# Eight-stage transformer kernel: hardware loops over token blocks written out as straight code

## Chip, cores and metric

The kernel runs on one core of one Trainium2 chip. The metric is the device time of one execution in microseconds (us). The median of several executions is compared.

## What is computed

The input x has 16 sequences of 256 tokens with 128 features, 4096 tokens in all, in fp32. Eight layers follow one another, and each has the same frame:

```
x = x + layernorm(layer(layernorm(x)))
```

The layers are, in order: single-head attention with a mask (called L0a below), a gated feed-forward (L0f), attention with landmarks and an iterative matrix inverse (L1a), a feed-forward with 64 routed experts and 2 shared ones (L1f), 16-head attention with rotary positions (L2a), a feed-forward with 16 routed experts of which 4 are used, and a shared one (L2f), 16-head attention again (L3a), and a four-layer feed-forward (L3f):

```
h = silu(x W1 * s1) * (x W2 * s2)
h = gelu(h H1 * t1);  h = gelu(h H2 * t2)
return h W3 * s3
```

The feed-forward of L0f is `(silu(x Wg) * (x Wu)) Wd`. In L1f and L2f each expert's activation is also multiplied by the token's weight for that expert.

## The kernel before

All of x stays on the chip, in the tile `x_all`. The eight stages run one after another; every engine has a program of its own for each stage, and the engines wait for one another through semaphores with a count.

A feed-forward stage (`ffn_stage`) and the first attention (`attention0`) cut the tokens into eight blocks of 512. In one block of a feed-forward stage, TensorE multiplies for each item k (128 hidden features) into the banks G and U, and C for the expert weights (lines 346, 348, 353). ScalarE applies the activation (line 428), VectorE multiplies (lines 478, 480, 486) into `hidden`, and TensorE sums up into Y (line 362). The work of neighbouring blocks is interleaved: during block n, ScalarE has copied block n-1's Y to `yT` (line 435), TensorE transposes it (line 318), VectorE takes its statistics (lines 181 and 185), GpSimd computes the reciprocal root (lines 190 and 193), VectorE normalises (line 201), and GpSimd adds to x (line 220). The next block's input is prepared in the same way (lines 150, 154, 160, 163, 172, and the transpose in line 310). In L3f the items 4 to 11 are two further layers (line 331).

The order on each engine is the order of the code. The blocks are run by the helper `blocks`. Block 0 and block 7 are written out with constants. Blocks 1 to 6 are three rounds of a hardware loop with two blocks in its body, in which the block number n is an expression of a register. Five stages use it (L0a, L0f, L1f, L2f, L3f) on TensorE, ScalarE, VectorE and GpSimd, and so does the loop of SyncE that stores the result in the last stage. The other three stages are straight code already.

Two helpers tell a number from a register. Where the count is a constant below one, `wait` leaves the wait out. Where the count comes from a register, `wait_apart` puts a semaphore increment behind the wait, so that the wait can't be merged with the next instruction:

```
    eng.wait_ge(sem, count)
    if not isinstance(count, int):
        eng.sem_inc(passed, 1)
```

It stands between the statistics and their aggregation (lines 150 and 154, lines 181 and 185), among other places. ScalarE's tables for its functions are loaded by `ACT_TABLE_LOAD` instructions, which the compiler places: Silu and Gelu in L3f do not share one, nor do Silu and Exp in L1f and L2f.

Of the kernel before, what the change touches and what calls it, by code (L numbers as in the profile page):

```python
# [30 lines left out]
def wait_apart(eng, sem, count, passed):  # L31
# [5 lines that stand above are left out]
# [31 lines left out]
def blocks(eng, count, body):  # L68


    body(0, 0, True, False)
    with eng.Fori(0, (count - 2) // 2) as i:
        body(2 * i + 1, 1, False, False)
        body(2 * i + 2, 0, False, False)
    body(count - 1, (count - 1) % 2, False, True)


class Core:
# [45 lines left out]
class Norms:  # L124
# [80 lines left out]
    def store(self, sp):  # L205

        def block(n):
            wait_apart(sp, self.yn_free, n + 3, self.core.sp_passed)
            at = bass.ds(self.tiles * n, self.tiles)
            sp.dma_start(self.core.out[:, at, :], self.core.x[:, at, :]).then_inc(self.core.stored, 16)  # L210

        count = TILES // self.tiles
        blocks(sp, count, lambda n, s, first, last: block(n))
        sp.wait_ge(self.core.stored, 16 * count)

    def add_to_x(self, pool, n, s):
# [20 lines left out]
def ffn_stage(nc, core, name, items, down, at, weights, prepare=None, router=None, final_bias=None,  # L237
# [6 lines left out]
    with ExitStack() as ctx:  # L244
# [57 lines left out]
        with nc.Block() as block:  # L302
            @block.tensor
            def _(pe):
# [93 lines left out]
                if route:  # L398
                    route.pe_logits(pe, 0, xnT[:, 0, :], xnT_done)
                    if first_expert == 0:  # L400
                        route.pe_transpose(pe, 0)
                blocks(pe, count, body)
                post_transpose(count - 1, (count - 1) % 2)

# [7 lines left out]
            def _(eng):  # L412
# [44 lines left out]
                if route:  # L457
                    route.act_exp(eng, 0)
                    if first_expert == 0:
                        route.act_copy(eng, 0, 0, item_full, 0, down_done, 0)  # L460
                blocks(eng, count, body)

            @block.vector
# [581 lines left out]
def rope_attention(nc, core, name):  # L1045
# [30 lines left out]
    with ExitStack() as ctx:  # L1076
# [34 lines left out]
        with nc.Block() as block:  # L1111
# [142 lines left out]
            def _(sp):  # L1254
# [36 lines left out]
                def program():  # L1291
                    for step, n in SP_ORDER:
                        if step[0] == "store":
                            store(n)
                        elif step[0] == "load":
                            load(n, step[1])
                        else:
                            if step[1] == 0 and n == 0:
                                sp.wait_ge(ones_made, 1)
                                for b in range(STACKS):  # L1300
                                    sp.dma_start(stack[b][1][ROWS:ROWS + 3, :, :], ones[:, :, :]).then_inc(ones_loaded, 16)
                            max_rows(n, step[1])
# [937 lines left out]
```

## Time and profile before

| | |
|---|---|
| median of 3 runs | 2455.09 us (2448.37 to 2456.68) |
| the profiled execution's own time | 2453.69 us |
| its span in the profile | 2451.9 us |
| TensorE busy | 2190.4 us, 89% |
| VectorE busy | 1390.8 us, 57% |
| ScalarE busy | 1094.1 us, 45% |
| GpSimd busy | 711.0 us, 29% |

Times inside the profile count from the start of the span. By the first and last instructions of their tiles, the five stages that use the loop run at about 12 to 126 us (L0a), 131 to 222 us (L0f), 820 to 1175 us (L1f), 1475 to 1819 us (L2f) and 2120 to 2452 us (L3f). In the profile PE is TensorE, PEld its weight loads, ACT ScalarE, DVE VectorE, POOL GpSimd and SP SyncE; a q behind an engine's name means that only its sequencer was at work (registers, branches, waits). A bracket at the end of a row is the engine's idle time before the instruction and what ended it; "issue" there means that nothing which the profile shows was waited for.

### The profile page before, as it was taken

What the parts mean: (1) busy time and instruction counts of PE and PEld (TensorE: products, weight loads), DVE (VectorE), ACT (ScalarE), POOL (GpSimd) and SP (SyncE); (2) the same over time, 40 slices, a digit from 0 to 9 for tenths busy, and PEclk for the clock granted to TensorE, in tenths of its full rate; (3) what the DMA queues carried; (4) which work ended last, traced back from release to release, by engine and by line L of the source; (5) the groups of instructions that cost most, each with busy time, mean ns of one, the idle gap of its engine ahead of it and who ended that gap; (6) DMA issues with size and microseconds to landing.
All of it is one profiled execution on the core that took longest, in us unless ns stands there. A gap on an engine that the chain in (4) does not pass through costs nothing. (4 is left out here: it accounts for less than half of the span.)

```text
span 2451.9 us, 49553 instructions
## 1 busy us (share of the span) xinstructions
PE 2190.4 (89%) x18388; PEld 1312.7 (54%) x18404; DVE 1390.8 (57%) x3750; ACT 1094.1 (45%) x1779; POOL 711.0 (29%) x1413
## 2 busy tenths in 40 slices
PE   6676899999998699999599987999978999799998
PEld 4533777777777344444366653444435666444443
DVE  6854455655564545554588856766657888312121
ACT  3422444444454344443277762333315777433332
POOL 2232233333332101010567640101035775301010
PEclk9987899999999799999799998999987999899999
DMA  2001000000000000000433310000014333000000
GB/s 61 0 8 49 2 3 3 3 3 3 3 3 3 14 1 0 0 0 1 117 106 106 103 41 14 1 1 1 0 54 116 104 102 95 2 5 9 4 9 9
DMA packets 55752, 70.74 MB, mean 29 GB/s; under 512 B 8258, under 2 KB 43394, under 8 KB 55010
## 3 DMA queue, kind: packets, MB, share of 16 engines
q1 hardware_dynamic: 54708, 66.68, 9.7%
q8 instruction: 135, 2.21, 0.4%
q0 software_dynamic: 832, 1.21, 0.2%
q14 instruction: 77, 0.63, 0.1%
HBM read 52.88 MB, written 14.68 MB: 28 GB/s over the span
## 5 line engine op out<-in xcount | busy, mean ns | idle before, releaser
L1323 DVE TENSOR_REDUCE L3a_neg_max<-L3a_R 128x4 f32<-128x1024 f32 x128 | 154.6, 1219 | 32.3 <-PE L3a_R L1127 31.7
L1323 DVE TENSOR_REDUCE L2a_neg_max<-L2a_R 128x4 f32<-128x1024 f32 x128 | 154.7, 1220 | 31.3 <-PE L2a_R L1127 30.6
L346 PE MATMUL L1f_G<-L1f_xnT,ffn_weights 128*128 128x512 f32 x320 | 166.3, 606 | 2.7 <-DVE L1f_hidden L486 1.5
L362 PE MATMUL L1f_Y<-L1f_hidden,ffn_weights 128*128 128x512 f32 x320 | 163.4, 597 | 1.1 <-ACT L1f_cwT L582 1.1
L428 ACT ACTIVATE L2f_activated<-L2f_G,zero 128x512 f32<-128x512 f32 (+1 forms) x104 | 71.5, 687 | 198.1 <-PE L2f_C L353 152.0
L486 DVE TENSOR_TENSOR L1f_hidden<-L1f_C,L1f_activated 128x512 f32<-128x512 f32 x128 | 88.5, 691 | 122.8 <-PE L1f_Y L362 61.9
L1214 ACT ACTIVATE L3a_expT<-L3a_R,zero 128x1024 f32<-128x1024 f32 x128 | 140.0, 1112 | 34.5 <-PE L3a_R L1139 34.3
L1214 ACT ACTIVATE L2a_expT<-L2a_R,zero 128x1024 f32<-128x1024 f32 x128 | 140.0, 1112 | 32.8 <-PE L2a_R L1139 32.6
L428 ACT ACTIVATE L1f_activated<-L1f_G,ffn_weights 128x512 f32<-128x512 f32 x128 | 87.8, 687 | 148.4 <-PE L1f_C L353 148.2
L478 DVE SCALAR_TENSOR_TENSOR L3f_hidden<-L3f_U,ffn_weights,L3f_activated 128x512 f32<-128x512 f32 x32 | 23.2, 744 | 222.4 <-ACT L3f_activated L428 222.2
L1540 PE MATMUL L1a_G<-L1a_3R_R_and_4z_u,L1a_R_and_u 64*64 64x72 f32 (+1 forms) x3072 | 114.9, 222 | 10.2 <-DVE L1a_3R_R_and_4z_u L1789 9.3
L1540 PEld LDWEIGHTS L1a_G<-L1a_3R_R_and_4z_u,L1a_R_and_u 64*64 64x64 f32 x3072 | 103.7, 134 | 38.0 <-DVE L1a_3R_R_and_4z_u L1789 21.2
L1786 DVE SCALAR_TENSOR_TENSOR L1a_3R_R_and_4z_u<-L1a_R_and_z,L1a_R_and_u 128x32 f32<-128x32 f32 x192 | 43.9, 229 | 139.2 <-ACT L1a_R_and_u L1683 135.0
L331 PE MATMUL L3f_C<-L3f_hidden,ffn_weights 128*128 128x512 f32 x256 | 120.3, 592 | 0.0
L1540 PE MATMUL L1a_G<-L1a_R_and_z 64*64 64x72 f32 x3072 | 117.2, 226 | 3.0 <-POOL L1a_R_and_z L1926 1.7
L346 PE MATMUL L2f_G<-L2f_xnT,ffn_weights 128*128 128x512 f32 (+1 forms) x208 | 110.1, 611 | 6.0 <-DVE L2f_hidden L486 5.3
L1540 PEld LDWEIGHTS L1a_G<-L1a_R_and_z 64*64 64x64 f32 x3072 | 102.9, 133 | 22.2 <-issue 10.6
L348 PE MATMUL L2f_U<-L2f_xnT,ffn_weights 128*128 128x512 f32 (+1 forms) x208 | 108.9, 606 | 0.0
L362 PE MATMUL L2f_Y<-L2f_hidden,ffn_weights 128*128 128x512 f32 (+1 forms) x208 | 105.6, 602 | 0.4
L1683 ACT ACTIVATE L1a_R_and_z<-L1a_G 128x288 f32<-128x288 f32 x160 | 63.9, 411 | 87.1 <-PE L1a_G L1540 81.5
L346 PEld LDWEIGHTS L1f_G<-L1f_xnT,ffn_weights 128*128 128x128 f32 x320 | 59.3, 191 | 80.1 <-issue 60.2
L480 DVE TENSOR_TENSOR L2f_activated_up<-L2f_U,L2f_activated 128x512 f32<-128x512 f32 x96 | 66.2, 690 | 54.4 <-ACT L2f_activated L428 48.8
(442 smaller groups left out, 4878.7 us busy)
## 6 DMA issues: line engine op xcount, KB each, us to landing
L2a_q_stack<-L2a_scratch SPq DMA_DIRECT2D x32, 288.0 KB
L2a_k_stack<-L2a_scratch SPq DMA_DIRECT2D x96, 96.0 KB
L3a_q_stack<-L3a_scratch SPq DMA_DIRECT2D x32, 288.0 KB
L3a_k_stack<-L3a_scratch SPq DMA_DIRECT2D x96, 96.0 KB
L2a_scratch<-L2a_parts SPq DMA_DIRECT2D x32, 192.0 KB, 3.5
L3a_scratch<-L3a_parts SPq DMA_DIRECT2D x32, 192.0 KB, 3.5
ffn_weights<-in_L1f_w SPq DMA_DIRECT2D x2, 1024.0 KB, 6.8
ffn_weights<-in_L3f_h SPq DMA_DIRECT2D x2, 1024.0 KB, 7.8
```

The costliest lines, as they stand in the source:

```text
L331: ins = pe.matmul(gate_bank(s, k)[:, :], items[k].deep[j][0], hid[:, items[src].buffer, :], start=j == 0, stop=j == 3)
L346: ins = pe.matmul(G[b][0:it.rows, :], it.gate, xnT[:, s, :], start=True, stop=True)
L348: ins = pe.matmul(U[b][0:it.rows, :], it.up, xnT[:, s, :], start=True, stop=True)
L362: ins = pe.matmul(Y[:, :], w, hid[0:items[k].rows, items[k].buffer, :], start=j == 0, stop=j == len(down) - 1 and not more)
L428: eng.activation(out, gate_bank(s, k)[0:it.rows, :], it.func, bias=core.zero[0:it.rows, :] if it.bias is None else it.bias, scale=1.0 if i ...
L480: ins = dve.tensor_tensor(to, U[b][0:it.rows, :], a, ALU.mult)
L486: ins = dve.tensor_tensor(out, C[b][0:it.rows, :], a, ALU.mult)
L1214: eng.activation(P[:, j % 4, :, :, :], chunk[R.slot(step, n)][:, :].rearrange("p (h k t) -> p h k t", h=2, k=tiles), ACT.Exp, bias=core.ze ...
L1323: dve.tensor_reduce(nmax[:, n % 2, c // 4, c % 2, at:at + 4], src, AX.X, ALU.max, negate=True)\
L1540: ins = pe.matmul(gx[g][half(c), q, cols], left[half(c), p, 0:MARKS], right[half(c), p, cols], start=True, stop=True)
L1683: copy = lambda out, src, scale=1.0: eng.activation(out, src, ACT.Copy, scale=scale)
L1786: ins = dve.scalar_tensor_tensor(F[:, unit(g), MARKS:WIDE], X[:, unit(g), MARKS:WIDE], 4.0, S[:, unit(g), MARKS:WIDE], ALU.mult, ALU.add)
```

## The change

`blocks` calls the body eight times with constants. The storing loop of the last stage is written out too.

```diff
@@ -68,11 +68,8 @@
 def blocks(eng, count, body):
 
 
-    body(0, 0, True, False)
-    with eng.Fori(0, (count - 2) // 2) as i:
-        body(2 * i + 1, 1, False, False)
-        body(2 * i + 2, 0, False, False)
-    body(count - 1, (count - 1) % 2, False, True)
+    for n in range(count):
+        body(n, n % 2, n == 0, n == count - 1)
 
 
 class Core:
@@ -210,7 +207,8 @@
             sp.dma_start(self.core.out[:, at, :], self.core.x[:, at, :]).then_inc(self.core.stored, 16)
 
         count = TILES // self.tiles
-        blocks(sp, count, lambda n, s, first, last: block(n))
+        for n in range(count):
+            block(n)
         sp.wait_ge(self.core.stored, 16 * count)
```

Line numbers behind the first edit fall by two or three. The work of each block, its order and all tiles are the same. Three places of the engines' programs show what else moves.

ScalarE in L3f, from the end of one block (the copy into `yT`) to the first activations of the next. L421 and L283 are the waits for the item's matmuls and for a buffer; ISA and REGISTER_ALU are instructions of the sequencer. Before, between the two blocks of the loop's body:

```order
L435 ACTIVATE L3f_yT<-L3f_Y,zero,ffn_weights 128x512
L421 ISA
L283 ISA
L428 ACT_TABLE_LOAD
L428 ACTIVATE L3f_activated<-L3f_G,zero,ffn_weights 128x512
L421 REGISTER_ALU
L283 REGISTER_ALU
L428 ACTIVATE L3f_activated<-L3f_G,zero,ffn_weights 128x512
```

The same place of the changed kernel:

```order
L433 ACTIVATE L3f_yT<-L3f_Y,zero,ffn_weights 128x512
L426 ACT_TABLE_LOAD
L426 ACTIVATE L3f_activated<-L3f_G,zero,ffn_weights 128x512 x4
L426 ACT_TABLE_LOAD
L426 ACTIVATE L3f_hidden<-L3f_C,zero,ffn_weights 128x512 x2
```

The register instructions are gone, and no instruction of the sequencer stands between the copy and the table load any more.

VectorE in L2f at the end of the loop's body. Before, the last product of a block, and the branch back to the body's first rows:

```order
L486 TENSOR_TENSOR L2f_hidden<-L2f_C,L2f_activated_up 128x512
L470 REGISTER_ALU
L480 TENSOR_TENSOR L2f_hidden<-L2f_U,L2f_activated 96x512
L72 REGISTER_ALU
L72 COMPARE_AND_BRANCH
```

The same place of the changed kernel, between any two of the blocks 1 to 6:

```order
L484 TENSOR_TENSOR L2f_hidden<-L2f_C,L2f_activated_up 128x512
L478 TENSOR_TENSOR L2f_hidden<-L2f_U,L2f_activated 96x512
L147 BN_STATS L2f_pre_stats<-x_all 128x6 x4
L151 BN_AGGR L2f_pre_mean_var<-L2f_pre_stats 128x2 x4
L169 TENSOR_SCALAR L2f_x_normed<-x_all,L2f_pre_mean_var,L2f_pre_rstd 128x128 x4
```

The branch is gone, and the next block's statistics follow in the code.

VectorE in L2f at the statistics of the next input, the first rows of the loop's body. Before:

```order
L72 ISA
L150 REGISTER_ALU
L150 BN_STATS L2f_pre_stats<-x_all 128x6
L150 ISA
L150 BN_STATS L2f_pre_stats<-x_all 128x6
L150 ISA
L150 BN_STATS L2f_pre_stats<-x_all 128x6
L150 ISA
L150 BN_STATS L2f_pre_stats<-x_all 128x6
L34 REGISTER_ALU
L154 BN_AGGR L2f_pre_mean_var<-L2f_pre_stats 128x2 x4
```

The changed kernel has the two rows of L147 and L151 shown above in their place: the address registers and the increment of line 34 between statistics and aggregation are gone. The same is true of the other four stages.

## Rows read from the trace of the kernel before

**Rows 1.** The page's first part: busy time, share, instructions of each engine
```profile
PE 2190.4 (89%) x18388; PEld 1312.7 (54%) x18404; DVE 1390.8 (57%) x3750; ACT 1094.1 (45%) x1779; POOL 711.0 (29%) x1413
```

**Rows 2.** Stages by stretch: start:end, length, busy of each engine, PEclk, DMA
```profile
914.00:956.00 42.00, 41.62 (x127) 18.74 (x125) 21.80 (x66) 18.87 (x26) 3.70 (x5) 1.00 0.00 1
66.00:79.00 13.00, 9.62 (x51) 7.13 (x50) 11.93 (x39) 5.66 (x15) 3.68 (x5) 1.00 0.00 0
```

**Rows 3.** Timeline of L3f, heads of blocks 6 and 7: start, us, instruction
```profile
2365.34 1.28 ACT L428 ACT_TABLE_LOAD   x1 [1.00 <-PE L3f_U L348]
...
2366.79 0.60 PE L318 MATMUL L3f_T<-ident,L3f_yT 128*128 128x128 f32 x4
...
2367.55 1.41 DVE L478 SCALAR_TENSOR_TENSOR L3f_hidden<-L3f_U,ffn_weights,L3f_activated 128x512 f32<-128x512 f32 x2 [30.08 <-ACT L3f_activated L428]
...
2368.36 1.12 PE L346 MATMUL L3f_G<-L3f_xnT,ffn_weights 128*128 128x512 f32 x2 [0.96 <-DVE L3f_hidden L478]
...
2404.23 1.28 ACT L428 ACT_TABLE_LOAD   x1
...
2406.67 0.60 PE L318 MATMUL L3f_T<-ident,L3f_yT 128*128 128x128 f32 x4
...
2407.14 1.12 PE L346 MATMUL L3f_G<-L3f_xnT,ffn_weights 128*128 128x512 f32 x2
```

**Rows 4.** The list of waits: total us, times, longest us
```profile
PE L3f_G L346 <- DVE L3f_hidden L478: 5.8, 6, 1.0
```

**Rows 5.** Line 72 in L2f, 1600 to 1620 us: duration ns, start us
```profile
L72 DVEq COMPARE_BRANCH  x1: 74/74/74, 1607.0 to 1607.0; - x1
...
L72 ACTq COMPARE_BRANCH  x1: 45/45/45, 1609.4 to 1609.4; - x1
L72 ACTq FUSED_REGOPS  x1: 68/68/68, 1609.7 to 1609.7; - x1
L72 DVEq FUSED_REGOPS  x1: 104/104/104, 1610.0 to 1610.0; - x1
```

**Rows 6.** Timeline of VectorE in L2f, behind that branch and at block 7's head
```profile
1610.22 0.87 DVE L150 BATCH_NORM_STATS2 L2f_pre_stats<-x_all 128x6 f32 x4 [2.59 <-issue]
...
1776.66 0.69 DVE L480 TENSOR_TENSOR L2f_activated_up<-L2f_U,L2f_activated 128x512 f32<-128x512 f32 x1 [4.36 <-ACT L2f_activated L428]
```

**Rows 7.** Timeline of ScalarE: copies of Y in L2f, one a block
```profile
1609.34 0.69 ACT L435 ACTIVATE L2f_yT<-L2f_Y,zero 128x512 f32<-128x512 f32 x1 [1.95 <-PE L2f_Y L362]
...
1651.82 0.69 ACT L435 ACTIVATE L2f_yT<-L2f_Y,zero 128x512 f32<-128x512 f32 x1 [1.95 <-PE L2f_Y L362]
...
1691.76 0.69 ACT L435 ACTIVATE L2f_yT<-L2f_Y,zero 128x512 f32<-128x512 f32 x1 [1.95 <-PE L2f_Y L362]
...
1734.08 0.69 ACT L435 ACTIVATE L2f_yT<-L2f_Y,zero 128x512 f32<-128x512 f32 x1 [1.95 <-PE L2f_Y L362]
```

**Rows 8.** Timeline of VectorE in L0f, statistics of blocks 5 and 6
```profile
198.32 0.88 DVE L181 BATCH_NORM_STATS2 L0f_post_stats<-L0f_T 128x6 f32<-128x128 f32 x4
...
199.35 0.38 DVE L185 BATCH_NORM_AGGREGATE L0f_post_mean_var<-L0f_post_stats 128x2 f32<-128x6 f32 x4 [0.15 <-DVE L0f_post_stats L181]
...
208.22 0.88 DVE L181 BATCH_NORM_STATS2 L0f_post_stats<-L0f_T 128x6 f32<-128x128 f32 x4
...
209.14 0.38 DVE L185 BATCH_NORM_AGGREGATE L0f_post_mean_var<-L0f_post_stats 128x2 f32<-128x6 f32 x4
```

**Rows 9.** Timeline of VectorE in L0a, aggregation in the loop
```profile
79.01 0.38 DVE L154 BATCH_NORM_AGGREGATE L0a_pre_mean_var<-L0a_pre_stats 128x2 f32<-128x6 f32 x4 [0.15 <-DVE L0a_pre_stats L150]
```

**Rows 10.** Timeline of ScalarE: copies of Y in L0f, one a block
```profile
175.29 0.69 ACT L435 ACTIVATE L0f_yT<-L0f_Y,zero 128x512 f32<-128x512 f32 x1 [1.26 <-PE L0f_Y L362]
...
185.19 0.69 ACT L435 ACTIVATE L0f_yT<-L0f_Y,zero 128x512 f32<-128x512 f32 x1 [1.26 <-PE L0f_Y L362]
...
195.28 0.69 ACT L435 ACTIVATE L0f_yT<-L0f_Y,zero 128x512 f32<-128x512 f32 x1 [1.26 <-PE L0f_Y L362]
```

**Rows 11.** The page's third part: a queue that fetches instructions
```profile
q8 instruction: 135, 2.21, 0.4%
```

## Prediction

> **What bounds the kernel now.** The page's first part comes first: TensorE is busy 89% of the span, no other engine above 57% [rows 1]. That average hides different limits, so I then read the five changed stages one by one, block by block, and asked of each: which engine has no gap, and what ends the gaps of TensorE. In L1f TensorE is busy 41.62 of 42.00 us [rows 2]: nothing that other engines save can be seen there. In L0a it is busy 9.62 of 13.00 us while VectorE is busy 11.93 [rows 2], so VectorE's chain sets the pace. In L3f TensorE waits once in each of six blocks for VectorE's first product, 5.8 us in all [rows 4]. In L2f and L0f a block is a round trip: transpose, statistics on VectorE, root on GpSimd, normalising, next transpose.
>
> The best tool for this change is in the profile itself: block 7 of each stage is already straight code, and blocks 1 to 6 are the loop. So each cost of the loop is the difference between two blocks of one trace. The sequencer's rows of the loop's line show what a branch costs where.
>
> **The change part by part.**
>
> *Table load in L3f.* Silu and Gelu alternate, so each block begins with a table load of 1.28 us. In block 6, in the loop, the load starts 1.00 us after the engine fell idle, and that idle time ends with TensorE's U: the wait for the matmuls is an instruction of its own, because its count is in a register, and it stands ahead of the load. In block 7 the load has no idle time before it, and is over before the matmuls that the activation needs [rows 3]. The order of the changed kernel has block 7's form at all block heads. What is late: in the loop TensorE runs from its transpose (2366.79) to the next G (2368.36) in 1.57 us, with 0.96 idle; in block 7 from 2406.67 to 2407.14, 0.47 us, with no idle [rows 3]. Saved: 1.10 us a block, and 6 blocks of the loop give 6.6. The bounds: 5.8, TensorE's recorded idle time alone [rows 4], and 6 x 1.28 = 7.7, the whole load. I take 6.6, because both blocks are measured at the same two instructions. Afterwards TensorE has no gap at a block head; the next to be late is nothing, it is the bound.
>
> *Backward branches.* On ScalarE in L2f the branch at 1609.4 is followed by the body's first instruction at 1609.7. On VectorE the branch at 1607.0 is followed by it at 1610.0 [rows 5], and the first statistics have 2.59 us of idle time that no semaphore explains [rows 6]. Queued behind it are the statistics, the normalising and the first product of the next block, and TensorE waits for that product. The copies of Y give the price in periods: 1651.82 - 1609.34 = 42.48 us with the branch, 1691.76 - 1651.82 = 39.94 without, 1734.08 - 1691.76 = 42.32 with it [rows 7]. A loop of three rounds branches back twice, so the sum is 2.54 + 2.38 = 4.9. This takes in whatever TensorE loses behind its pause. Bounds: nothing, if the fetch is owed at that place in straight code too, and 2 x 3.0 = 6.0, the gap from branch to body on VectorE. I take 4.9. The other engines' branches in L2f, and all those in the other stages, leave no such gap; I cost them at nothing, covered by queued work, and without that cover at the 0.3 us of ScalarE's branch each.
>
> A rule of the Trainium skill bears on this. "Runtime: NRT & Kernel Launch", section Instruction fetch mechanics, says that an engine holds only two blocks of 256 instructions (TensorE more) and fetches ahead in sequence, and that a taken branch to a target outside forces a fetch before execution goes on. The gap on VectorE agrees in kind; L2f has the longest loop body of that engine. Another page, "Advanced Engine Details and Errata", section Control Flow Timing, gives a compare-and-branch about 108 ns. By that figure the two branches would be worth 0.2 us instead of 4.9, and the sum 10.0 instead of 14.7; the gap of 3.0 us decides against it for this branch.
>
> *Increment between statistics and aggregation.* In the loop the aggregation starts 1.03 us after the statistics (198.32 to 199.35), with 0.15 idle; in the straight block 0.92 us after (208.22 to 209.14) [rows 8]. So 0.11 us goes wherever this pair lies on the path. In L2f the pair behind the post-transpose lies on it, once a block: 6 x 0.11 = 0.7. In L0a VectorE is the bound and runs both pairs in each block, with the same 0.15 of idle time [rows 9]: 12 x 0.11 = 1.3. In L0f once a block, 0.7. Bounds for each pair: nothing and 0.15. In L3f and L1f it is covered by TensorE's full queue; uncovered it would be 0.11 a block.
>
> *Register arithmetic and addresses.* The loop has a few register instructions a block. L0f shows them where it is a short round trip: its periods alternate, 185.19 - 175.29 = 9.90 and 195.28 - 185.19 = 10.09 [rows 10]. The first block of the body takes 0.19 us more. Straight code should give the shorter form three times: 0.6. So L0f gives 0.7 + 0.6 = 1.3; I take 1.2, since the two overlap in part. Elsewhere I cost this at nothing: in L1f and L3f TensorE's work hides it, in L0a sequencers run ahead of VectorE. Uncovered in the four others it would be 0.19 x 3 each, 2.3 us more.
>
> *Moved and added.* No arithmetic and no DMA is added; the last stage's eight stores keep their order and are issued by SyncE with nothing behind them but its final wait. What grows is code, which has to be fetched once.
>
> The sum: 6.6 + 4.9 + 0.7 + 1.3 + 1.2 = 14.7 us. The profiled execution took 2453.69 us (span 2451.9 and 1.8 around it), so 2439.0. The median of the runs is 1.4 us above that execution; from it the sum gives 2440.4. I say **2439**.
>
> **The rivals.**
>
> *The branch gap stays* (chance 0.10). The 2.59 us are shown as idle without a cause. If they are a fetch that straight code also waits for at that place, 4.9 us are not gained: 2453.7 - 9.8 = 2443.9. For it: only VectorE in L2f has the gap, so code length matters. Against it: block 7 of the same stage follows in sequence behind a branch not taken, and VectorE's idle time there ends with ScalarE's activation, not with nothing [rows 6].
>
> *The table load stays on the path* (0.05). Then 6.6 are missing: 2453.7 - 8.1 = 2445.6. This would be if the wait still came ahead of the load, or if VectorE were late with something else; block 7 speaks against both.
>
> *Both of these, the change does little* (0.04): 2453.7 - 3.2 = 2450.5, no change that can be told.
>
> *Straight code stalls for its fetches* (0.03), the case that ends slower. The instruction queue moved 135 packets, 2.21 MB [rows 11], for the code before. The unrolled blocks add fetches in places where loop bodies were at hand. Price: the one visible fetch, 2.6 us [rows 6]. With one such stall on the path per unrolled block, 30 blocks cost 78 us, less 14.7: 2453.7 + 63.3 = 2517. It decides from six stalls on, which eat the gain (6 x 2.6 = 15.6); nine make the kernel slower by more than 0.3%. Against it: the blocks 0 and 7 of the five stages and three whole stages are straight code now, each part of it run once and so fetched for that one time, and in L3f's block 7 TensorE goes on without idle time [rows 3]. The page on the runtime named above also says that fetching in sequence is mostly hidden.
>
> **How the numbers follow.** The forecast has 0.78, the rivals 0.10, 0.05, 0.04 and 0.03. Its own range is 2435 to 2443: the upper bounds of L3f and of the branches add 1.1 + 1.1 us and the uncovered registers 2.3, the lower bound of L3f and half of the small terms take 0.8 + 1.6, and of the three runs before the upper two lie 1.6 us apart. The range of 8 in 10 reaches up to the first two rivals: 2434 to 2445. A measurement of this kernel tells a change from none at about 0.3%, 7.4 us. Faster by more: the forecast and the first two rivals, less some for spread near the limit, 0.91. Within it: 0.06. Slower: 0.03.
>
> **What would show each step.** In the profile after, L3f's table loads at block heads follow the copy of Y with no idle time, TensorE's wait there for VectorE is gone, and the stage's periods fall by 1.1 us. In L2f no idle time without a cause remains on VectorE, and all periods are near 39.8. L0a's periods fall by 0.2 us, L0f's lie near 9.8, L1f's stay. Idle time marked "issue" on VectorE or TensorE at new places, or a lower granted clock in L1f, would make the prediction wrong.

## The result and the profile after

| | before | after |
|---|---|---|
| median of 5 runs each | 2455.48 us (2448.37 to 2456.68) | 2429.32 us (2426.18 to 2433.51) |
| profiled execution | 2453.69 us, span 2451.9 | 2428.49 us, span 2426.7 |

The ratio is 0.990, with a 95% interval of 0.9881 to 0.9918. By the medians the kernel became faster by 26 us, about 1%. The prediction of 2439 with a range of 2434 to 2445 had the sign and too little of the size: 14.7 us forecast, 25.2 us between the two profiled executions.

The rows that answer to [rows 1, 11], with the page's row of the granted clock between them:

```profile
PE 2176.3 (90%) x18404; PEld 1307.0 (54%) x18404; DVE 1389.8 (57%) x3750; ACT 1095.8 (45%) x1779; POOL 709.5 (29%) x1413
...
PEclk9987999999999799999799997999988999899999
...
q8 instruction: 147, 2.41, 0.4%
```

The work is the same; what is gone is idle time. The fetch queue moved 12 packets more, and there is no new idle time "issue" of 1 us or more on VectorE.

Where the 25.2 us went is read from the distance between the same instruction of two blocks. Each row here is a sum of six such periods (L0a: first score on VectorE, blocks 1 to 7; the others: the copy into `yT` on ScalarE, blocks 0 to 6). Both kernels were profiled a second time, and the gain of that second pair stands in brackets where it differs:

| stage | before | before, again | after | after, again | predicted gain | gain |
|---|---|---|---|---|---|---|
| L0a | 77.11 | 77.11 | 75.35 | 75.38 | 1.3 | 1.8 |
| L0f | 60.24 | 60.25 | 58.66 | 58.68 | 1.2 | 1.6 |
| L1f | 255.66 | 255.69 | 251.50 | 251.51 | 0 | 4.2 |
| L2f | 244.77 | 242.70 | 238.20 | 238.26 | 5.6 | 6.6 (4.4) |
| L3f | 239.24 | 239.25 | 232.73 | 232.71 | 6.6 | 6.5 |
| from L0f's last copy to L1f's first | 658.25 | 658.51 | 653.41 | 653.51 | 0 | 4.8 (5.0) |

Unrounded, that is 25.4. The rest nearly cancels: after is 0.9 us longer in the first period of L0a and 1.4 from L1f to L2f, and shorter by 0.7 from L0a to L0f, 1.1 from L2f to L3f and 0.3 at the start.

**L3f**, the head of block 6, answers to [rows 3] (timeline: start, us, instruction):

```profile
2340.26 1.28 ACT L426 ACT_TABLE_LOAD   x1
...
2341.56 0.78 ACT L426 ACTIVATE L3f_activated<-L3f_G,zero,ffn_weights 128x512 f32<-128x512 f32 x1
...
2342.70 0.60 PE L316 MATMUL L3f_T<-ident,L3f_yT 128*128 128x128 f32 x4
...
2343.18 1.13 PE L344 MATMUL L3f_G<-L3f_xnT,ffn_weights 128*128 128x512 f32 x2
```

The load has no idle time ahead of it, and TensorE goes from transpose to G in 0.48 us instead of 1.57. The wait of [rows 4] is gone from the list.

**L2f**, copies of Y and VectorE's statistics, answers to [rows 6, 7]:

```profile
1597.63 0.69 ACT L433 ACTIVATE L2f_yT<-L2f_Y,zero 128x512 f32<-128x512 f32 x1 [1.95 <-PE L2f_Y L360]
1637.33 0.69 ACT L433 ACTIVATE L2f_yT<-L2f_Y,zero 128x512 f32<-128x512 f32 x1 [1.95 <-PE L2f_Y L360]
```

```profile
1595.85 0.86 DVE L147 BATCH_NORM_STATS2 L2f_pre_stats<-x_all 128x6 f32<-128x128 f32 x4
```

All six periods are 39.70, and the statistics have no idle time ahead of them.

**L0a and L0f** (VectorE) answer to [rows 8, 9]: 0.92 us from statistics to aggregation, and no idle time.

```profile
195.00 0.88 DVE L178 BATCH_NORM_STATS2 L0f_post_stats<-L0f_T 128x6 f32<-128x128 f32 x4
195.92 0.38 DVE L182 BATCH_NORM_AGGREGATE L0f_post_mean_var<-L0f_post_stats 128x2 f32<-128x6 f32 x4
...
78.43 0.38 DVE L151 BATCH_NORM_AGGREGATE L0a_pre_mean_var<-L0a_pre_stats 128x2 f32<-128x6 f32 x4
```

**L1f** is the surprise. TensorE had 41.62 of 42.00 us [rows 2]; now (stretch, busy of each engine, PEclk):

```profile
906.00:948.00 42.00, 42.00 (x128) 19.25 (x127) 22.39 (x68) 18.90 (x26) 3.78 (x6) 1.00 0.00 1
```

Before, the four items that run while VectorE works on the routing looked like this on TensorE, and VectorE's product between them so:

```profile
931.43 1.02 PE L362 MATMUL L1f_Y<-L1f_hidden,ffn_weights 128*128 128x512 f32 x2
932.60 1.12 PE L346 MATMUL L1f_G<-L1f_xnT,ffn_weights 128*128 128x512 f32 x2 [0.15 <-DVE L1f_hidden L486]
...
935.03 1.12 PE L346 MATMUL L1f_G<-L1f_xnT,ffn_weights 128*128 128x512 f32 x2 [0.22 <-DVE L1f_hidden L486]
...
937.07 1.02 PE L346 MATMUL L1f_G<-L1f_xnT,ffn_weights 128*128 128x512 f32 x2
```

```profile
934.28 0.69 DVE L486 TENSOR_TENSOR L1f_hidden<-L1f_C,L1f_activated 128x512 f32<-128x512 f32 x1 [0.21 <-DVE L1f_left L638]
```

After:

```profile
922.41 1.02 PE L360 MATMUL L1f_Y<-L1f_hidden,ffn_weights 128*128 128x512 f32 x2
923.39 1.12 PE L344 MATMUL L1f_G<-L1f_xnT,ffn_weights 128*128 128x512 f32 x2
...
925.53 1.12 PE L344 MATMUL L1f_G<-L1f_xnT,ffn_weights 128*128 128x512 f32 x2
...
927.58 1.02 PE L344 MATMUL L1f_G<-L1f_xnT,ffn_weights 128*128 128x512 f32 x2
```

```profile
924.79 0.69 DVE L484 TENSOR_TENSOR L1f_hidden<-L1f_C,L1f_activated 128x512 f32<-128x512 f32 x1
```

The first fence of each pair spans 5.64 us before and 5.17 after: 0.47 of the block's 0.69. The idle time written at the rows was 0.37. The starts of matmuls show the rest, which their modelled ends hide: from Y to G it is 1.17 us before and 0.98 after, 0.19 apart, where the row names 0.15.

### The profile page after: what moved, and what is told of

It reads as the page before. It is cut to its first block and busy times, and to the rows that moved or that the text cites. A ratio compares the mean times of both kernels' runs of the same rounds, so it can differ in the third digit from the quotient of the medians.

```text
span 2426.7 us, 47738 instructions
## 1 busy us (share of the span) xinstructions
PE 2176.3 (90%) x18404; PEld 1307.0 (54%) x18404; DVE 1389.8 (57%) x3750; ACT 1095.8 (45%) x1779; POOL 709.5 (29%) x1413
```

## The experiments

Sixteen runs: the two kernels once more, unchanged, and fourteen others, built on the changed kernel unless the text says otherwise. "Of before" is a ratio to the kernel before as it was measured beside each run; its median lay between 2451.99 and 2455.48, so medians of different groups of runs can be some 3 us apart for that reason alone. The kernels that loop again use one edit, with another list each time:

```diff
-def blocks(eng, count, body):
-    for n in range(count):
-        body(n, n % 2, n == 0, n == count - 1)
+LOOPED = ['L1f PE', 'L1f ACT', 'L1f DVE', 'L1f POOL']
+def blocks(eng, count, body, where):
+    if where not in LOOPED:
+        for n in range(count):
+            body(n, n % 2, n == 0, n == count - 1)
+        return
+    body(0, 0, True, False)
+    with eng.Fori(0, (count - 2) // 2) as i:
+        body(2 * i + 1, 1, False, False)
+        body(2 * i + 2, 0, False, False)
+    body(count - 1, (count - 1) % 2, False, True)
```

### L1f: who pays for the 0.69 us a block

All four engines loop in L1f.

> The changed kernel, with the loop put back on all four engines of L1f alone. Theory 1 (L1f's loop costs 0.69 us a block, as its periods of 42.61 before and 41.92 after say): six periods of L1f near 42.6, 4.1 us above the changed kernel, near 2433. Theory 2 (L1f gained because TensorE came into it in another state of its clock, not by the missing loop): periods stay at 41.92, near 2429. In both, the three attention stages that no edit touches may differ by a few us from run to run if the grant of the clock falls at random; if the 4.5 us that they gained in the profile come from the shorter code ahead of them, L1a keeps its gain of 4.8 here.

Measured: 2439.45 us (2432.43 to 2440.70), 0.9925 of before [0.9897, 0.9952]. L1f has 255.63 us, as before; every other feed-forward stage stays as after. The loop costs L1f 4.1 us. The time missed its 2433 by 6 us: from L0f's last copy to L1f's first this kernel took 658.66 us, as before, although its L0 is straight code. The last group of experiments comes back to that.

VectorE alone, `LOOPED = ['L1f DVE']`:

> The changed kernel with the loop on VectorE in L1f alone. L1f's period is 42.61 with all four engines looped and 41.92 with none; increments alone gave 42.02. Theory 1 (VectorE's registers in the routing's chain and in the products make TensorE wait): 42.4 to 42.6, 3 to 4 us in sum. Theory 2 (ScalarE's or TensorE's registers): 42.1 or less, 1 us in sum.

ScalarE alone, `LOOPED = ['L1f ACT']`:

> The changed kernel with the loop on ScalarE in L1f alone. Theory 1 (VectorE's registers cost L1f its 0.69 us a block): periods within 0.1 of 41.92. Theory 2 (the table loads and activations behind waits from registers do): 42.3 to 42.6.

Measured: 2432.13 us (0.9913 of before, [0.9893, 0.9933]) and 2433.40 us (0.9912, [0.9894, 0.9929]). The medians can't part them; the periods can: L1f 254.26 with VectorE's loop, 252.90 with ScalarE's. That is 0.46 and 0.23 us a block, together the 0.69. For ScalarE both expectations missed, since 42.15 us lies between them. VectorE's product behind the routing, first with its own loop, then with ScalarE's:

```profile
925.33 0.69 DVE L493 TENSOR_TENSOR L1f_hidden<-L1f_C,L1f_activated 128x512 f32<-128x512 f32 x1 [0.21 <-DVE L1f_left L645]
```

```profile
927.18 0.69 DVE L493 TENSOR_TENSOR L1f_hidden<-L1f_C,L1f_activated 128x512 f32<-128x512 f32 x1
```

The 0.21 us behind the engine's own work are those of two register instructions that stand ahead of the product. They come twice in a block. The kernel with the increments alone, which follows, has no such idle time there.

ScalarE's share is the table load again. In each block of L1f it loads the table for Exp and then the one for Silu, and the second load waits for TensorE where its wait comes from a register. First with ScalarE's loop, then with VectorE's:

```profile
965.11 1.28 ACT L435 ACT_TABLE_LOAD   x1 [0.17 <-PE L1f_C L360]
```

```profile
963.17 1.28 ACT L435 ACT_TABLE_LOAD   x1
```

The kernel before has the same 0.17 us of idle time at this load, the changed kernel none. That is 0.17 of the 0.23; the rest was not traced.

### The increment between statistics and aggregation

```diff
     eng.wait_ge(sem, count)
-    if not isinstance(count, int):
-        eng.sem_inc(passed, 1)
+    eng.sem_inc(passed, 1)
```

> The changed kernel, straight everywhere, with the increment behind a wait kept although its count is a constant: between statistics and aggregation, and in the routing of L1f and L2f. Theory 1 (the increments, not the registers, hold VectorE up): L0a's periods 12.8 in place of 12.57, L0f's 9.9 in place of 9.78, L2f's 39.8 to 39.9 in place of 39.70, L1f's up by 0.3 to 0.7 from 41.92; 5 to 8 us in sum. Theory 2 (only a count from a register costs time, a constant one is free with or without the increment): all periods as in the changed kernel.

Measured: 2466.84 us (2460.33 to 2474.11), 1.0046 of before [1.0032, 1.0059]. A block costs 0.22 us more in L0a, 0.12 in L0f and L2f, 0.10 in L1f and nothing in L3f. So the increment is 0.22 of L0a's 0.29 us a block, about half of L0f's 0.26 and of the 0.23 by which L2f's ordinary blocks fell, and a seventh of L1f's 0.69. The loss in the median comes from elsewhere: the helper is used for TensorE's waits all over L1a, and from L0f's last copy to L1f's first it took 687.3 us instead of 653.4. In that stretch the trace has 792 semaphore instructions more than that of the changed kernel, 752 of them on TensorE and 40 on VectorE. These 33.9 us are no part of what the change gained, since both kernels leave the increment out where the count is a constant; up to 5 of them can be the clock's, as the last group of experiments shows.

### L3f: the load behind the wait

```diff
         weights_prepared = sem("weights_prepared")
+        act_passed = sem("act_passed")
...
                     eng.wait_ge(item_full, n * per + k + 1)
+                    if name == "L3f" and k == 0 and n > 0:
+                        eng.sem_inc(act_passed, 1)
```

> The changed kernel, straight everywhere, with one semaphore increment on ScalarE in L3f behind the wait for the first item's matmuls, in the blocks 1 to 7, so that the table load has to wait for them. Theory 1 (the load behind the wait is the whole cost of L3f's loop): six periods of 39.87 in place of 38.79 and the last block 1.1 longer too, 7.6 us in sum. Theory 2 (register waits on VectorE and TensorE are part of it): less than 5 us in sum.

Measured: 2437.41 us (2436.26 to 2441.99), 0.9931 of before [0.9906, 0.9956]. L3f's periods rise from 38.79 to 39.78, the last one from 38.35 to 39.34: 0.99 seven times. The other stages stay. The load waits as it did before:

```profile
2347.02 1.28 ACT L429 ACT_TABLE_LOAD   x1 [1.00 <-PE L3f_U L347]
```

ScalarE's own loop in L3f, `LOOPED = ['L3f ACT']`:

> The changed kernel with the loop back on ScalarE in L3f alone, so that its table load stands behind waits with a register again. Theory 1 (the load behind such a wait is the 1.09 us a block of L3f): 39.87 us a block, six periods 239.2 us, as before. Rival (part of it is the other engines' registers and increments; the edit with a constant wait ahead of the load gave 0.99): 39.5 to 39.8 us a block.

Measured, one execution: 2434.94 us, L3f 238.63, a period 39.77. The rival's number is right. A wait that stands ahead of the load gives 0.98 of the 1.09 us, whether a register or an increment puts it there. That leaves 0.1 us a block for the loops of the other engines, none of which was looped alone in L3f.

### L2f: the stall behind the backward branch

VectorE loops in L2f, `LOOPED = ['L2f DVE']`.

> The changed kernel, with the loop put back on VectorE in L2f alone. Theory 1 (the branch back on VectorE costs 2.5 us, twice, and its increments 0.11 to 0.2 a block): periods near 39.9 in four blocks and near 42.4 in the blocks behind the two branches, 5 to 6.6 us in sum. Theory 2 (the gap needs the other engines' loops too, for they start the block late together): the gap on VectorE is there, but no period above 40.5, sum under 2.

Measured: 2431.84 us, 0.9910 of before [0.9884, 0.9936]; L2f 240.22. Both theories missed: there is a branch and no stall. Line 78 is the loop's; the rows are of the sequencer (duration ns, start us):

```profile
L78 DVEq COMPARE_BRANCH  x1: 63/63/63, 1599.0 to 1599.0; - x1
L78 DVEq FUSED_REGOPS  x1: 104/104/104, 1599.3 to 1599.3; - x1
```

0.3 us lie between branch and body, not the 3.0 of [rows 5]. So I moved the body: 144 memsets of one element each at the kernel's start, on VectorE.

```diff
+        pad, padded = core.sbuf("pad", [1, 144]), ctx.enter_context(nc.semaphore("padded"))
...
+            @block.vector
+            def _(dve):
+                for q in range(144):
+                    ins = dve.memset(pad[:, q:q + 1], 0.0)
+                ins.then_inc(padded, 1)
+                dve.wait_ge(padded, 1)
```

> The changed kernel with the loop on VectorE in L2f alone, in which the branch back took 0.3 us and no stall was seen, and with 144 tiny memsets at VectorE's start. Theory 1 (place of the body in the code): by the count of instructions it now lies across three blocks of 256, the stall of 2.6 us appears behind both branches, two periods of 42.4, 4.7 us more than without the memsets. Theory 2 (the stall needs the loops of the other engines or stages): periods as without the memsets, 40.1 and 39.9.

Measured: 2436.57 us, 0.9921 of before [0.9897, 0.9946]; L2f 245.37, 5.15 more. The stall is back, in the same loop:

```profile
L78 DVEq COMPARE_BRANCH  x1: 69/69/69, 1597.5 to 1597.5; - x1
L78 DVEq FUSED_REGOPS  x1: 104/104/104, 1600.5 to 1600.5; - x1
```

```profile
1600.78 0.87 DVE L156 BATCH_NORM_STATS2 L2f_pre_stats<-x_all 128x6 f32 x4 [2.72 <-issue]
```

The kernel before, with 80 such memsets:

> The kernel before, all its loops in place, with 80 tiny memsets on VectorE at the very start, while it waits for its input. They move all later code of VectorE by some 80 instructions. Theory 1 (the stall of 2.6 us behind L2f's branch is a fetch, and there is one only where the loop's body lies across one more block of code than the engine holds): by my count of the instructions the body then lies inside two blocks of 256, the stall is gone, L2f's periods of 42.5 and 42.3 fall to 40.1, and the kernel is some 4.7 us faster than before, near 2450. Theory 2 (the stall belongs to a long body with its registers wherever it lies): periods of 42.4 stay, near 2455.

Measured: 2453.73 us, 0.9997 of before [0.9988, 1.0007]. A miss: 2.68 and 2.40 us of "issue" stay, L2f has 244.94. With 110 memsets instead:

> The kernel before with 110 memsets of one element on VectorE at the start (0.1 us each at most, under the first loads); all loops are kept. By my count VectorE's body of L2f (319 instructions) begins at instruction 2163 in before and at 2245 with 80 memsets, and both showed the idle stretches of 2.4 to 2.7 us in L2f; in the kernel with one loop on VectorE it began at 2531 without them and at 2677 with them. Counted in blocks of 256 (the Trainium skill, Runtime: NRT & Kernel Launch, Instruction fetch mechanics) these starts are 115, 197, 227 and 117 within their block. With 110 memsets this one begins at 2275, which is again 227. Theory 1 (the place within a block of 256 decides): no idle stretch over 1 us at the head of VectorE's body, L2f's six periods sum to 244.77 - 4.9 = 239.9 us, and the time is 2455.5 - 5 = 2450.5. Rival (something other than that place decides, such as the other loops around or the count of the distance in another unit): the stretches stay, 244.8 in L2f and 2455.

Measured: 2451.16 us (2445.24 to 2454.52), 0.9977 of before [0.9967, 0.9988]. Both stalls are gone, L2f has 240.58. The third shift, 254 memsets on the kernel with the loop:

> Straight code but VectorE's loop in L2f, with 254 memsets on VectorE at the start, so that the body of the loop moves by 256 instructions from where it stood without memsets. Theory 1 (the place within a block of 256 decides): as without memsets, no idle stretch of 2.4 us or more, six periods of L2f 240.2 us. Rival (the longer the shift the worse, or chance from run to run): the stretches are there as with 144 memsets, 245.4 us.

Measured, one execution: 2431.27 us, L2f 240.76, no stall. Six positions in all:

| kernel | start of the body, my count | remainder by 256 | stall |
|---|---|---|---|
| before | 2163 | 115 | yes |
| before, 80 memsets | 2245 | 197 | yes |
| before, 110 | 2275 | 227 | no |
| loop on VectorE in L2f | 2531 | 227 | no |
| the same, 144 | 2677 | 117 | yes |
| the same, 254 | 2787 | 227 | no |

The place of a loop's body in the code decides whether its branch stalls, and a shift by 256 gave the same answer as none; straight code doesn't have the question. The Trainium skill, "Runtime: NRT & Kernel Launch", Instruction fetch mechanics, has the engine hold two blocks of 256 instructions. By that rule a body has the stall where it touches three blocks. With my counts as they stand (319 instructions, the starts above) the rule fails: the body at 115 would end at 434, inside two blocks, and it stalls, while the one at 227 would end at 546 and doesn't. No common shift of the starts mends that for a body of fewer than 340.

My count of the body is too small. The traces of all these kernels record 359 instructions of VectorE from one branch back to the next in L2f. With 359, all six rows fit the rule if every start lies 39 to 58 places further on than I counted. That shift was not measured, so the place is shown as the cause and the two blocks only as a rule that can be made to fit. The other loops of the kernel before agree: VectorE's bodies in L0a, L0f, L1f and L3f have 257 recorded instructions or fewer, too few to touch three blocks of 256, and no branch back there has such a stall.

### The first attention stage after L0

No edit touches L1a, and it gained 4.8 us. The two kernels once more, unchanged:

> The changed kernel once more, unchanged, for the stages that the change doesn't touch. Theory 1 (the head of the first attention stage after L0 takes one of two forms by chance, 27.0 and 33.4 us or 28.8 and 37.0 us for its first two blocks, with the clock's rise): any of the two, and the sums of the feed-forward stages repeat to 0.1 us (L0f 58.66, L1f 251.50, L2f 238.20, L3f 232.73). Rival (the form follows the code): 27.0 and 33.4 again, L1f's first result at 864.9 within 0.5 us.

> The kernel before once more, unchanged. Theory 1 (the form of the first attention stage after L0 is chance): either form, with a time near 2449 where it is the fast one, and the feed-forward sums repeat to 0.1 us (L0f 60.24, L1f 255.66, L2f 244.77, L3f 239.24), the idle stretches at the head of VectorE's body in L2f with them. Rival (the form follows the code): 28.8 and 37.0 us again, 2455.

Measured, one execution each: 2425.93 us, first two blocks 27.03 and 33.44; 2452.88 us, 28.79 and 36.81. Each kept its form. So I looped L0 again, `LOOPED` being L0a and L0f on all engines:

> The changed kernel with the loops back in L0a and L0f on all four engines. Theory 1 (the loops of L0 cost only in L0): L0a 12.85 us a block instead of 12.56, L0f's six periods 60.2 us instead of 58.7, which is 3.3 us in sum, all other feed-forward stages as after, and the time 2429.3 + 3.3 = 2432.6. Rival (the loops of L0 also decide the form of the first attention stage behind them): 28.8 and 37.0 us for its first two blocks, 658.3 us from L0f's last block to L1f's first, and the time 2429.3 + 3.3 + 4.8 = 2437.4, in the median of all runs.

Measured: 2437.51 us (2435.77 to 2441.87), 0.9942 of before [0.9929, 0.9955]. Theory 1 expected 2432.6 and the rival 2437.4. That the rival is met to 0.1 us is luck: the kernel before had 2451.99 beside this run and 2455.48 beside the changed one. L0a's periods are back at 12.85, L0f has 60.23, and the attention stage takes 658.51 us. One of the two stages alone:

> The changed kernel with the loop back in L0f alone. Theory 1 (chance decides the form of the first attention stage): L0f 60.2 us, L0a 12.56 us a block, either form behind. Rival (L0f's loop decides it): 28.8 and 37.0 us.

> The changed kernel with the loop back in L0a alone. Theory 1 (chance decides the form of the first attention stage): L0a 12.85 us a block, L0f 58.7 us, either form behind. Rival (L0a's loop decides it): 28.8 and 37.0 us.

Measured, one execution each: 2436.20 and 2436.25 us; 659.10 us in the attention stage with 28.78 and 36.72 at its head, and 656.46 us with 28.50 and 35.05. So L0f alone gave the rival's numbers, and L0a alone neither form. L0a's periods are 12.85 as expected, and L0f has 59.93 where 60.2 was.

What differs is the clock granted to TensorE at the head of L1a. The same three stretches, from 16 to 28 us behind the stage's first transpose, in the changed kernel:

```profile
240.51:244.51 4.00, 2.81 (x34) 2.09 (x32) 0.89 (x2) 1.11 (x2) 0.00 (x0) 0.79 0.00 0
244.51:248.51 4.00, 3.90 (x76) 3.76 (x80) 0.43 (x2) 1.01 (x2) 0.00 (x0) 0.63 0.02 4
248.51:252.51 4.00, 4.00 (x54) 2.88 (x48) 0.91 (x2) 0.27 (x1) 0.98 (x2) 0.51 0.00 0
```

and with L0 looped:

```profile
245.55:249.55 4.00, 3.84 (x34) 2.63 (x32) 0.90 (x2) 0.09 (x1) 0.00 (x0) 0.50 0.00 0
249.55:253.55 4.00, 2.88 (x55) 2.91 (x56) 0.00 (x0) 2.03 (x2) 0.00 (x0) 0.50 0.02 4
253.55:257.55 4.00, 4.00 (x52) 3.18 (x52) 0.49 (x3) 0.00 (x0) 0.00 (x0) 0.50 0.00 0
```

Both enter the stage at 0.50 (1.2 GHz), after a pause of TensorE. In the first the clock goes up for a few microseconds (0.79 and 0.63 in the mean of two stretches), in the second it stays down. Over all profiles with the code of L1a unchanged: of ten with L0 as straight code six have 653.4 to 653.7 us and four 654.9 to 658.7; of seven with a loop in L0 (four of the kernel before and its padded versions among them) none is under 656.4. Straight code in L0 goes with the fast form in six of ten profiles, a loop in L0 in none of seven. The four slower ones are the kernels that loop in L1f on all engines, or on VectorE in L2f with or without memsets. Each was profiled once, while the two kernels that were profiled twice kept their form, so chance from run to run and an effect of code elsewhere are not told apart. The cause of the 4.8 us stays open: that the loops of L0 bear on it is likely and not shown, and nothing here shows what makes the clock rise early.

## Why the prediction was wrong

**The step that failed** is the one on L1f: "nothing that other engines save can be seen there", and "in L1f and L3f TensorE's work hides it". Its term was 0, and the loop costs 4.1 us there. I read 41.62 of 42.00 us as full. 0.38 us a block are 2.3 us in six, more than each of the three small terms that I did count, and the periods show that the real loss, 0.69, is nearly twice as long. TensorE is nearly full there, but not always ahead: while the routing occupies VectorE, an item's product on VectorE is what the next G waits for, and a product that starts 0.21 us late is a late matmul. Two thirds of the 0.69 are VectorE's loop, mostly its register instructions. One third is ScalarE's, and most of that is the table load behind a register's wait, the mechanism that I had priced in L3f and had not looked for in L1f. In L3f the increments did cost nothing, as forecast; the registers there cost at most 0.1 us a block.

**The second miss** is L1a, 4.8 us in the profiles. It was put at nothing without a reason; no term or rival had it. It is larger than L1f's, and its cause stays open: what the runs show is the granted clock at the stage's head. l0_looped has 8.2 us more than the changed kernel in the median, and 3.3 of these are in L0.

**Table load in L3f**: right. 6.6 forecast, 6.5 measured; the wait ahead of the load is 0.98 or 0.99 us of each block by two different edits, and 0.1 of the 1.10 that I gave to the load is something else.

**Backward branches in L2f**: right in place and size, 4.9, for that profiled execution. But the price isn't one number. The second execution of the kernel before has the same stalls, 2.47 and 2.42 us, and periods of 41.40 and 41.32. The period behind the first stall, in the first execution and in the second, differs in the granted clock (PEclk, the third value from the end of the row):

```profile
1609.34:1651.82 42.48, 40.37 (x109) 18.22 (x110) 30.08 (x106) 13.47 (x19) 3.94 (x7) 0.96 0.00 0
```

```profile
1613.42:1654.83 41.41, 38.99 (x111) 17.49 (x110) 30.00 (x106) 13.59 (x20) 3.95 (x7) 1.00 0.00 0
```

A period with the stall is 1.4 to 1.5 us longer than its neighbours, and 1.0 to 1.1 more where the clock falls behind it. Of the 1.4, about 0.25 stay without any stall: with 110 memsets the periods behind the two branches are 40.19 and 40.17, beside 39.93. I had said that the 4.9 take in what TensorE loses behind its pause; that they do so only sometimes I couldn't see in one trace, and that the clock fell behind both stalls in the profiled execution, so that 4.9 came out, is luck: by the second pair of profiles L2f's whole gain is 4.4. The rival "the branch gap stays" is refuted for straight code.

**Increment**: right, 0.10 to 0.12 us where it lies on the path. L0a has 0.29 us a block. The increments are 0.22 of it, which is the 1.3 of the forecast; the other 0.07 leads to the measured 1.8 and is register work that I had costed at nothing there. In L2f the periods without a branch fell by 0.23, of which 0.12 is the increment; the other 0.11 is the register work that I had costed at nothing there. That is 0.7 of the 1.0 us by which L2f's 5.6 fell short; the rest is the first period in the loop, 40.18 where the others have 39.93.

**Registers in L0f**: right, the periods no longer alternate. 1.6 for 1.2, because one period before was 10.18, neither of the two forms that I had read. It is 9.90 in the kernel that loops L0f alone, and there the loop costs 1.25 us in all.

**Straight code stalls for its fetches**: didn't happen.

With L1f's term alone mended the time would have been 2434.8, inside the range and still 6.3 us above the profiled 2428.49. With the small ones too the sum is 20.6 us and the time 2433.1. What is left is L1a's 4.8. The range ended at 2434, and all the terms set to nothing had 2.3 us between them in it.

## What to carry to other kernels

An engine that is busy 99% of a stretch can still wait in every block: compare the starts of the same instructions in two blocks before a term is set to nothing, since the ends are modelled. A wait with a computed count is an instruction of its own, and what stands behind it (a table load, a product in a chain) starts late; constants in straight code take it away. A stall at a branch depends on where the body lies in the code, so adding unrelated instructions elsewhere can bring it or remove it, and one loop variant doesn't settle its price.

## What the runs showed of the hardware that I had not expected

- A backward branch on VectorE to a body of 359 recorded instructions takes 0.3 us or 3.0 us to the next instruction, by the body's place alone; 30 more memsets at the start of the kernel take 4.4 us off L2f (244.94 to 240.58).
- A pause of 2 us of TensorE (2.01 and 1.90 in the two executions of the kernel before) is sometimes followed by a lower clock, 0.96 in the mean over the next period, and sometimes not (1.00), in the same kernel. The first period of L0a takes two lengths as well: 10.37 and 11.57 us in two executions of the kernel before, 11.27 and 10.38 in two of the changed one.
- Increments behind waits cost nothing in L3f and some 29 to 34 us in the stage between L0f and L1f, where many short operations of four engines follow each other. Of the 792 added there 752 stand on TensorE; what each of them costs was not traced.
